# First transposes ahead of 22 clock-keeping products, in a decoder stack on eight cores

## What was changed

Two edits. In the list the transposes of stream 0 come ahead of the first 22 products. In TensorE's program the wait for VectorE's five instructions is now its own and stands before the first `warm` step; the wait for the first weights stands before the first step that is none of input_turn, zero_rows and warm.

```diff
 ORDER = """
-warm:22 input_turn:0 rows:0 rows:1 zero_rows:0 first_q:0.0 q:0.0 k:0.0 lengths:0.0 zero_rows:3 first_q:0.1 zero_rows:1
+input_turn:0 warm:22 rows:0 rows:1 zero_rows:0 first_q:0.0 q:0.0 k:0.0 lengths:0.0 zero_rows:3 first_q:0.1 zero_rows:1
...
                 h_now = {}
-                waited_first = waited_layer0 = False
+                waited_ones = waited_first = waited_layer0 = False
                 for step in steps:
                     kind = step[0]
-                    if kind not in ("input_turn", "zero_rows") and not waited_first:
+                    if kind == "warm" and not waited_ones:
+
+                        pe.wait_ge(ones_set, 5)
+                        waited_ones = True
+                    if kind not in ("input_turn", "zero_rows", "warm") and not waited_first:
 
                         pe.wait_ge(first_weights_in, 16)
-                        pe.wait_ge(ones_set, 5)
                         waited_first = True
```

## What the kernel has to compute

```python
# layer 0 (post-norm); the start of the kernel is this layer's self-attention
Q = einsum('bsd,hdk->bhsk', x, Wq1); K = ...; V = ...
energy = einsum('bhsk,bhtk->bhst', Q, K)
lengths = sum(energy[:, :, 0, :] != 0, axis=-1)         # from the first query of each head
energy = where(cols >= lengths, -inf, energy)            # and the causal mask
z = softmax(energy / sqrt(8)) @ V
x1 = layernorm(x + z)
x2 = layernorm(x1 + mha(x1, context, no causal mask))
x  = layernorm(x2 + relu(x2 @ fc1.T + b1) @ fc2.T + b2)
# layer 1: the same plan, heads of width 64, padding mask, output projections, FFN of 512
# layer 2: pre-norm, rotary embedding on q and k, gelu FFN of 512
# layer 3: pre-norm, full attention, then a mixture of 8 experts:
logits = h @ router.T; vals, idx = top_k(logits, 2); gates = softmax(vals)
out = x + sum over the 2 picked experts of gate * (gelu(h @ fc1[e].T + b) @ fc2[e].T + b)
```

## Baseline

| what | value |
|---|---|
| median of 3 runs | 578.85 us (578.32 to 645.93) |
| the profiled execution's own time | 577.48 us |
| its span, slowest core (3) | 575.7 us |
| spans of all cores | 572.9 to 575.7 us |
| TensorE busy | 526.5 us (91%) |
| VectorE busy | 435.5 us (76%) |
| ScalarE busy | 335.6 us (58%) |
| GpSimd busy | 249.2 us (43%) |
| granted TensorE clock, mean of each core | 0.99 to 0.994 |

### One profiled run, no edit

How to read it: one execution, slowest core, us unless ns; L and a number is a source line. 1 busy time by engine, 2 the same in 40 slices (tenths; PEclk the granted TensorE clock), 3 DMA queues, 4 the chain that set the end, 5 groups by cost and what they waited for, 6 DMA issues and landing times. The chain is left out here.

```text
span 575.7 us, 18798 instructions; the slowest of 8 cores (572.9 to 575.7 us)
## 1 busy us (share of the span) xinstructions
PE 526.5 (91%) x7494; PEld 415.5 (72%) x7494; DVE 435.5 (76%) x1081; ACT 335.6 (58%) x703; POOL 249.2 (43%) x354
## 2 busy tenths in 40 slices
PE   3889889999999999999999999899989987979994
PEld 2556556686878787787886767678866776869984
DVE  2998888878877966886865989995888899825752
ACT  1477686554535335353443548678888884728752
POOL 0245646512110302230469975738734543524550
PEclk9999899999999999999999999999999999999999
DMA  7353002000002000000000412210000000121212
GB/s 215 83 131 149 17 24 93 2 3 2 2 1 67 2 1 3 2 3 2 1 2 2 147 39 75 85 48 2 1 3 3 3 3 2 34 58 44 71 47 79
DMA packets 12229, 22.31 MB, mean 39 GB/s; under 512 B 2616, under 2 KB 9152, under 8 KB 11440
## 3 DMA queue, kind: packets, MB, share of 16 engines
q1 hardware_dynamic: 11152, 19.05, 11.2%
q0 software_dynamic: 992, 2.06, 1.1%
HBM read 18.52 MB, written 3.88 MB: 39 GB/s over the span
## 5 line engine op out<-in xcount | busy, mean ns | idle before, releaser
L1690 POOL TENSOR_SCALAR rstd<-stat 128x2 f32<-128x2 f32 x52 | 11.8, 227 | 216.5 <-DVE stat L1263 215.7
L1133 ACT ACTIVATE pT<-work 128x512 f32<-128x512 f32 x128 | 69.0, 597 | 53.5 <-PE work L864 52.7
L1398 DVE TENSOR_REDUCE top<-sc 128x16 f32<-128x1024 f32 x64 | 76.4, 1217 | 9.6 <-PE sc L842 6.5
L1411 DVE TENSOR_TENSOR probs<-sc,top 128x1024 f32<-128x1024 f32 x64 | 77.5, 1216 | 1.4 <-PE work L864 1.0
L1124 ACT ACTIVATE probs<-probs 128x1024 f32<-128x1024 f32 x64 | 66.9, 1055 | 12.6 <-DVE probs L1411 12.2
L864 PE MATMUL work<-const,probs 128*128 128x128 f32 x512 | 67.8, 276 | 4.2 <-ACT probs L1124 3.8
L1714 POOL TENSOR_SCALAR rows_out<-raw,stat,rstd 128x128 f32<-128x128 f32 x88 | 70.2, 807 | 2.4
L864 PEld LDWEIGHTS work<-const,probs 128*128 128x128 f32 x512 | 56.2, 141 | 11.5 <-ACT probs L1124 6.1
L757 PE MATMUL work<-hT,w_sb 128*128 128x256 f32 x192 | 48.2, 383 | 0.0
L1314 DVE TENSOR_SCALAR keys<-work,col 128x256 f32<-128x256 f32 x64 | 30.8, 483 | 22.9 <-PE work L757 22.8
L1079 ACT ACTIVATE keys<-work,col 128x256 f32<-128x256 f32 x64 | 30.2, 475 | 28.6 <-PE work L757 28.5
(11 more groups left out here) (190 smaller groups left out, 1149.8 us busy)
## 6 DMA issues: line engine op xcount, KB each, us to landing
w_sb<-weights SPq DMA_DIRECT2D x9, 512.0 KB, 4.4
w_sb<-weights SPq DMA_DIRECT2D x2, 1024.0 KB, 8.1
w_sb<-weights SPq DMA_DIRECT2D x1, 2048.0 KB, 9.1
row<-rows SPq DMA_DIRECT2D x1, 1344.0 KB, 9.4
w_sb<-weights SPq DMA_DIRECT2D x1, 1280.0 KB, 5.7
xs<-no_rows SPq DMA_DIRECT2D x4, 315.9 KB, 3.8
c_tok<-xs SPq DMA_DIRECT2D x19, 66.5 KB, 1.9
probs<-ys SPq DMA_DIRECT2D x3, 256.0 KB, 3.3
```

What stands on the lines that cost most here:

```text
L1133: nc.scalar.activation(pT[:, u % 2, 4 * half:4 * half + 4, :], bank, ACT.Copy)\
L1398: nc.vector.tensor_reduce(top[:, u % 2, :].rearrange("p (g j) -> p g j", g=RG), shift_operands(u)[0], X_AXIS, ALU.max).then_inc(max_done, 1)
L1411: nc.vector.tensor_tensor(probs4, S4, top4, ALU.subtract).then_inc(scores_read, 1)
```

## A guess before measuring

The prediction took one chain from the first weights to the first q product to bound the start. Filling TensorE's wait would move q 3.8 us earlier, nearly all reaching the end: 578.85 - 3.8 = 575.0 us, range 573.5 to 577.6.

## Measured

Change in run time: -0.58%.

Median 575.35 us after the change against 578.85 us before. Some executions of either kernel are slow, with a lower granted clock on some cores (up to 645.93 us before, 636.92 us after), so the two are compared by the fast ones alone. Their ratio is 0.9942, 95% interval 0.9931 to 0.9954: times 578.85 us, that is 3.4 us less, between 2.7 and 4.0 us. That is within the 2% which counts as no change, but clear of noise.

What follows compares the result with a forecast made beforehand.

Steps and rivals of the forecast that it cites:

- the chain: At the start: first weights, 22 products, stream 0's transposes, ScalarE's copy, first q; reordering it brings q 3.8 us sooner.
- TensorE is 91% busy, so the shift at the start reaches the end: Whole kernel: TensorE has no slack to swallow the shift, so nearly all of the 3.8 us shows at the end.
- The x loads are in time: Stream 1: loads land in about 6 us each, issued by 3.6 us, before its transposes move from 14.39 to about 10.6.
- The 22 products take 3.94 us again and q moves by 3.8 us: Kernel start: products keep their slow first part, end near 8.5 to 8.9 us; q goes from 12.47 to about 8.7.
- The strongest way to the other side: After the products: sparser work lets the clock fall, first q, k and scores run slow, costing over 3.8 us; about 581 us.

## Looking back

### Why the prediction was right

- **The main cause.** TensorE spent its first 6.7 us (mean of eight cores) waiting for the first weights, ahead of 22 products that don't read them. With the change those products run from 4.5 us, inside the wait, and the transposes and ScalarE's copy are out of the chain too. The first q product starts at 8.88 us instead of 11.92. Of these 3.0 us, 2.2 are the earlier start of the products, 1.0 the transposes and the copy, less 0.2 for products that ran a little longer. The end moved by 3.4 us (575.35 against 578.85 us). With the order of the steps changed alone the kernel gained 1.3 us (0.5 to 2.1), with the place of the waits changed alone 2.5 us (1.5 to 3.5).
- **TensorE is 91% busy, so the shift at the start reaches the end.** Right as far as it can be read. In the profiled runs the eight cores' mean shift was 3.1 us at 43 us and 3.0 us at 488 us. With the order changed alone a kernel stood 1.6 us ahead at 43 us and ended 1.3 us ahead; with the waits changed alone, 2.5 and 2.5 us. Behind 488 us a single execution says little: the mean span of the profiled pair fell by only 1.7 us, while the timed runs give 2.7 to 4.0 us.
- **The x loads are in time.** Right: on core 3 the x loads took 4.6 us in the median, and the second stream's transposes moved from 14.39 to 11.21 us. Behind the first transposes TensorE waited for no DMA in the first 60 us, on any core.
- **The 22 products take 3.94 us again and q moves by 3.8 us.** The size missed. 3.94 us was read from core 3 alone, and it was the short end of the eight cores even then (3.94 to 4.88 us); after the change core 3 took 4.90 us, and its first q and k (1.41 us instead of 1.03) were still in part slow. Core 3's weights also landed last of all, at 7.77 us against a mean of 6.69, which made the wait look longer than it is. q moved 3.45 us on core 3 and 3.0 us in the mean. The Trainium skill, page "TensorE: Matmul & The Clock Gate", section "Part 1: The HAM clock gate (the "warmup" mystery)", says that the number of slow matmuls at a kernel's start differs between runs of one kernel. Here the spread is between cores of one execution: the same 22 products took 3.82 to 4.90 us.
- **A gain that the prediction did not have.** In the profile before, on two of the eight cores (0 and 1) the clock fell back between the first q and the first scores, and the scores ran slow. Core 0 of the kernel before:

```profile
11.59 0.64 PE L695 MATMUL work<-const,res 128*128 128x128 f32 x2
12.76 1.13 PE L766 MATMUL work<-hT,w_sb 128*128 128x256 f32 x4 [0.54 <-ACT hT L1065]
...
16.56 1.91 PE L829 MATMUL sc<-attT,quad_rows 128*128 128x512 bf16 x4
```

  The granted clock there was 0.50 from 16 to 18 us, which is the lower of its two levels, 1.2 GHz; the same four products take 1.02 us at 2.4 GHz. In the profiles of the changed kernel and of the kernel with the order changed alone no core shows this; with the waits changed alone, where the transposes and the copy again stand between the products and q, cores 3 and 6 show it. So the mean shift grew from 3.0 us at q to 3.4 us at 28 us. What these four cores share is that their 22 products took 4.87 to 4.88 us, so the clock rose late, and that the gap followed; in the changed kernel three cores took 4.90 us with no gap behind, and the clock stayed up. That the gap in front of q is what lets the clock fall fits this, but no run isolated it. The 0.4 us did not last: by 43 us the mean shift was 3.1 us again, as three cores of the changed kernel stopped for 0.6 to 1.4 us at about 36 us, waiting for nothing that a semaphore shows.
- **The strongest way to the other side: the clock falls back, and q, k and the scores run at the low clock.** It did not happen on any core of the profile after. The kernel without the first 22 products shows its price: q could start at 6.65 us, but q and k took 2.08 us instead of 1.03, the first mask products of the scores 1.91 instead of 1.02, and the 2.2 us by which q came sooner were gone at 28 us.

The mechanism held, and the direction with it. That the predicted 575.0 us came within 0.4 us of the measured 575.35 us is in part luck: q moved by 3.0 us in the mean and not by 3.8, the shift was 3.0 us still at 488 us, and the measured 3.4 us at the end has an interval (2.7 to 4.0 us) that holds both.

### What to carry to other kernels

Where an engine waits at the start for data that its first work doesn't read, give each wait to the first step that needs it, and put the filler work inside the wait: here TensorE was the bottleneck, and of 3.0 us gained at the start 3.0 us was left at 488 us. Read the length of such filler, and the landing of the data, from all cores and not from the one on the page; here they differed by a quarter and by 2 us. Adding instructions ahead of a busy stretch can bring a pause of TensorE, so look at the whole first stage after such an edit. Where filler must be longer, wider products held TensorE as long as twice as many narrow ones, with 0.38 us of pause in the mean instead of 1.85.

### What the runs showed of the hardware

- TensorE can stop with every input ready. At about 36 us it paused for 0.6 to 1.4 us on three of eight cores of the changed kernel, 332 matmul records after the start. With 22 more products ahead it paused behind 331 to 334 records, which is 20 records up in the program, on all eight cores (seven of them for 1.3 to 2.7 us); with no first products, behind 331 records on three cores; with as much TensorE time ahead but no more instructions, behind 330 to 332 records on three cores (0.3, 0.9 and 1.8 us).
- The end of the pause follows the delivery of instructions in all seven profiles. All 26 pauses ended 1.25 to 1.61 us after a 16 KB packet of kind "instruction" on queue q8 had ended, and in the 30 cases without a pause TensorE reached the place 1.41 us or more after that. That this packet brings TensorE's next instructions is inferred from this timing. In the changed kernel the data transfers were over before each pause of 0.6 to 1.4 us began, so they did not hold TensorE up while it paused. That they had delayed the packet (the DMA engines were 0.91 busy from 31 to 34 us on core 5 with 44 products, and the packet started at 35.34) is possible, but no run isolated it.
- After a pause of 2.4 to 2.7 us the granted clock fell to 0.50, the lower level, on three cores; after 0.5 to 1.9 us it stayed at 1.00 on the other five. Against the kernel before, the eight cores lost 2.8 us in the mean between 28 and 43 us; the pauses were 1.85 us in the mean there, against 0.21 us in the kernel before.
- Products that nobody reads paid for themselves here: leaving out 22 let q start 2.2 us earlier, and the kernel was 1.3 us behind at 28 us and 1.0 us behind at 43 us. At the end the difference (1.2 us by the timed runs) is within noise.
